# Probabilities in six buffers, scores a slot sooner, and side work of ScalarE and Pool placed anew in an attention kernel

**Profiler page.** The page is one execution under the profiler, slowest core; times in us unless marked ns, Lnnn a source line. Parts: engine busy times, 40 slices in busy tenths (PEclk is TensorE's granted clock), DMA queues, the critical chain, the costliest instruction groups (busy, mean ns, idle before and its releaser), DMA issues.

```text
span 697.3 us, 16263 instructions
## 1 busy us (share of the span) xinstructions
PE 602.0 (86%) x4808; PEld 326.0 (47%) x4808; DVE 494.3 (71%) x1245; ACT 444.7 (64%) x894; POOL 468.5 (67%) x657
## 2 busy tenths in 40 slices
PE   1458999898997999998898989899999999998851
PEld 1224455555454555555454545455555555454330
DVE  3157867787786778787687878787979887888122
ACT  2202767776757677776568677777768686767641
POOL 7421766768687576768576776767687876757642
PEclk9995999999999999999999999999999999999985
DMA  7323040404122141404112131404131212200100
GB/s 158 86 60 103 7 124 3 128 18 111 36 67 78 20 115 22 122 20 116 34 50 80 32 114 23 124 17 116 30 101 45 71 55 48 73 17 17 33 16 15
DMA packets 83914, 43.72 MB, mean 63 GB/s; under 512 B 30672, under 2 KB 83728, under 8 KB 83728
## 3 DMA queue, kind: packets, MB, share of 16 engines
q1 hardware_dynamic: 82752, 42.34, 23.3%
q10 hardware_dynamic: 1072, 0.27, 0.2%
HBM read 8.66 MB, written 4.19 MB: 18 GB/s over the span
## 4 chain that ended last, share of the span: by engine, by line
PE 41%; POOL 16%; ACT 15%; issue 11%; SPq 9%; DVE 4%; DMA 3%; ACTq 0%; POOLq 0%; DVEq 0%
PE pv_ps L402 13%; PE max_ps L427 10%; ACT probs L538 9%; POOL probs L815 7%; PE score_ps L380 6%; SPq L290 4%; DMA q_rows<-m_parts 3%; POOL ln L784 2%; ACT z L564 2%; SPq L318 2%; PE score_ps L383 2%; PE aux_ps L473 2%; PE aux_ps L462 2%; PE aux_ps L411 1%; PE score_ps L387 1%
## 5 line engine op out<-in xcount | busy, mean ns | idle before, releaser
L625 DVE TENSOR_REDUCE neg_max<-max_ps 128x1 f32<-128x352 f32 (+15 forms) x768 | 376.2, 525 | 139.8 <-PE max_ps L427 138.5
L538 ACT ACTIVATE probs<-score_ps 128x512 f32<-128x512 f32 x640 | 344.3, 605 | 88.6 <-PE score_ps L380 68.6
L815 POOL TENSOR_SCALAR_AFFINE_SELECT probs<-probs 128x512 f32<-128x512 f32 x256 | 280.1, 1107 | 152.3 <-ACT probs L538 152.0
L427 PE MATMUL max_ps<-k_max,q_rows 104*128 104x32 bf16 (+15 forms) x1024 | 244.9, 306 | 18.6 <-DVE neg_max L625 10.2
L427 PEld LDWEIGHTS max_ps<-k_max,q_rows 104*128 104x128 bf16 x1024 | 122.7, 149 | 139.8 <-DVE neg_max L625 81.8
L402 PE MATMUL pv_ps<-probs,v_ones 128*32 128x512 f32 (+3 forms) x2048 | 182.3, 452 | 6.4 <-POOL probs L815 2.9
L380 PE MATMUL score_ps<-q_rows,k_rows 107*128 107x512 bf16 x256 | 90.5, 396 | 22.3 <-ACT probs L538 17.7
L402 PEld LDWEIGHTS pv_ps<-probs,v_ones 128*32 128x32 f32 x2048 | 47.9, 110 | 73.7 <-issue 57.6
L383 PE MATMUL score_ps<-q_rows,k_rows 107*128 107x384 bf16 x256 | 77.8, 331 | 0.3 <-ACT probs L538 0.3
L564 ACT ACTIVATE z<-x,ln 128x128 f32<-128x128 f32 x64 | 26.4, 483 | 61.4 <-POOL ln L823 61.4
L384 PE MATMUL score_ps<-q_rows,k_rows 107*128 107x128 bf16 x256 | 56.1, 219 | 0.0
(11 more groups left out here) (86 smaller groups left out, 541.3 us busy)
## 6 DMA issues: line engine op xcount, KB each, us to landing
q_rows<-q SPq DMA_DIRECT2D x144, 128.0 KB
xa<-in_L_attn_x_dram SPq DMA_DIRECT2D x16, 256.0 KB, 4.6
xr<-in_L_attn_x_dram SPq DMA_DIRECT2D x64, 64.0 KB, 2.5
out_dram<-o_sb SPq DMA_DIRECT2D x64, 64.0 KB, 2.1
k_max<-kf SPq DMA_DIRECT2D x16, 144.0 KB
k_max<-kf SPq DMA_DIRECT2D x16, 108.0 KB
q_rows<-one_hot SPq DMA_DIRECT2D x3, 512.0 KB, 6.7
q_rows<-m_parts SPq DMA_DIRECT2D x96, 8.0 KB, 2.5
```

The costliest lines, as they stand in the source:

```text
L427: s = pe.matmul(max_ps[:, k % 3, n * width:n * width + width], half[:, i:8 * T:NTILE], k_max[ring][0:K_MAX, n64, PAIR * second:PAIR * seco ...
L538: act.activation(probs[kind][:, 512 * n:512 * n + 512], score_ps[:, (ring + chunk) % 3], ACT.Exp, scale=SCALE).then_inc(exp_done, 1)
L625: dve.tensor_reduce(neg_max[:, p, tiles[0]:tiles[0] + n], src, AX_X, ALU.max, negate=True).then_inc(max_done, 1)
L815: pool.affine_select(out=v, in_=v, compare_op=ALU.is_ge, fill=0.0, base=0, pattern=[[0, 4], [1, TQ], [TQ, 8]], channel_multiplier=-1).then ...
```

**Starting point.**

| | before |
|---|---|
| median of 3 runs | 699.42 us (697.46 to 699.68) |
| the profiled execution: its time | 699.03 us |
| span of its trace | 697.3 us |
| TensorE busy | 602.0 us (86%) |
| VectorE busy | 494.3 us (71%) |
| Pool busy | 468.5 us (67%) |
| ScalarE busy | 444.7 us (64%) |
| mean granted TensorE clock | 0.957 |

**Reference program.**

```python
x = x + attn(layernorm(x))          # x: 16 x 512 x 128, f32
x = x + ffn(layernorm(x))

def attn(x):                        # 16 heads of size 8, one key and one value head for all
    latent = x @ Wc_down            # 128 -> 64
    q = (latent @ Wq_up).reshape(B, T, 16, 8)
    k, v = split(latent @ Wkv_up)   # 8 and 8
    att = einsum('bthd,bsd->bhts', q, k) / sqrt(8)
    att = softmax(where(causal, att, -inf))
    return einsum('bhts,bsd->bthd', att, v).reshape(B, T, 128) @ Wc_proj

def ffn(x):
    scale = maximum(act_scale, 1e-5)
    x_int = clip(round(x / scale), -127, 127)
    return einsum('bsi,oi->bso', x_int * scale, ternary_weight - 1.0) + bias
```

**Change tried.** The scores and exponentials of a unit run three slots ahead of its products instead of two, with six buffers of probabilities. TensorE's transposes and projection of stage c in slots 3 and 4 come ahead of the last two score chunks of the slot. VectorE's sum, statistics and moments of the second layer norm come one place sooner, its clipping of z one place or two later. ScalarE copies the products behind the exponentials of slots 5 and 11 instead of ahead of those of slots 6 and 0, makes z in slots 6 and 7 in place of 6, and xn in slot 8 in place of 7 and 8. Pool does the small steps of the second normalisation ahead of the mask of slot 5, those of the first in slot 6 in place of 4, the rounding of z in slot 8 ahead of the mask in place of slot 7, and x1b in slot 9.

```diff
--- before.py
+++ after.py
@@ -40,7 +40,8 @@
 CHUNKS = 40
 UNITS = 12
 SLOTS = UNITS
-B_FROM = 10
+B_FROM = 9
+PROBS = 6
 
 
 STEPS = [(p, g, tiles) for p in range(2)
@@ -162,7 +163,7 @@
         m_parts = sb("m_parts", [128, 2, PARTS, NTILE], BF16)
 
 
-        probs = [sb(f"probs{n}", [128, w], F32) for n, w in enumerate((2048, 2048, 1024))]
+        probs = [sb(f"probs{n}", [128, (2048, 2048, 1024)[n % 3]], F32) for n in range(PROBS)]
         y_raw = sb("y_raw", [128, 2, T], F32)
         y_inv = sb("y_inv", [128, NT * H // 2], F32)
         y_t = sb("y_t", [128, NT, C], F32)
@@ -394,7 +395,7 @@
                 wait(pe, masked, b * MASKS + (4 * hq + (1, 3, 4)[kind]))
                 if kind == 0 and hq % 2 == 0:
                     wait(pe, pv_copied, b * 2 + hq // 2)
-                v, p = v_ones[ring], probs[kind][:, :]
+                v, p = v_ones[ring], probs[unit % PROBS][:, :]
                 pieces = {0: [(0, 0, 32)], 1: [(1, 0, 32), (3, 24, 32)], 2: [(2, 0, 16)]}[kind]
                 for j, at, pitch in pieces:
                     heads = p.rearrange("p (r a i) -> p r a i", r=4, i=pitch)
@@ -445,12 +446,6 @@
                         products(it - 2, rb, slot)
                     if m:
                         maxima(it - 1, rm, 4 * slot + 1)
-                    next(steps, None)
-                    if m:
-                        maxima(it - 1, rm, 4 * slot + 2)
-                    next(steps, None)
-                    if slot == 0 and c:
-                        turn_products(it, it - 3, 1, "Yb")
                     if slot == 3 and c:
                         aux_wait(it, "Yt")
                         for n in range(NT):
@@ -462,6 +457,12 @@
                             s = pe.matmul(aux_ps[:, 128 * n:128 * n + 128], yT[:, 128 * n:128 * n + 128], wp_sb[:, :],
                                           start=True, stop=True)
                         s.then_inc(aux_filled, 1)
+                    next(steps, None)
+                    if m:
+                        maxima(it - 1, rm, 4 * slot + 2)
+                    next(steps, None)
+                    if slot == 0 and c:
+                        turn_products(it, it - 3, 1, "Yb")
                     if slot == 9 and on(it, has_next):
                         wait(pe, xn_done, (it + 2) * NT)
                         aux_wait(it, "Qtr")
@@ -534,8 +535,8 @@
                     chunk = 10 * hq + 4 * kind + n
                     wait(act, score_ready, b * CHUNKS + (chunk + 1))
                     if n == 0:
-                        wait(act, pv_done, b * UNITS + (unit - 2))
-                    act.activation(probs[kind][:, 512 * n:512 * n + 512], score_ps[:, (ring + chunk) % 3],
+                        wait(act, pv_done, b * UNITS + (unit - PROBS + 1))
+                    act.activation(probs[unit % PROBS][:, 512 * n:512 * n + 512], score_ps[:, (ring + chunk) % 3],
                                    ACT.Exp, scale=SCALE).then_inc(exp_done, 1)
 
             def copy_products(b, pair):
@@ -545,30 +546,30 @@
             def turn(it, ring):
                 q, m, b, c = (on(it, s) for s in (has_q, has_m, has_b, has_c))
                 for slot in range(SLOTS):
-                    if slot == 0 and c:
-                        copy_products(it - 3, 1)
-                    if slot == 6 and b:
-                        copy_products(it - 2, 0)
                     if slot < B_FROM and b:
                         exps(it - 2, (ring - 2) % RING, UNITS - B_FROM + slot)
                     if slot >= B_FROM and m:
                         exps(it - 1, (ring - 1) % RING, slot - B_FROM)
+                    if slot == 5 and b:
+                        copy_products(it - 2, 0)
+                    if slot == 11 and b:
+                        copy_products(it - 2, 1)
                     if slot == 3 and c:
                         wait(act, aux_filled, aux_use(it, "Yt") + 1)
                         act.copy(yT[:, :], aux_ps[:, :]).then_inc(aux_free, 1)
-                    if slot == 6 and c:
+                    if slot in (6, 7) and c:
 
                         wait(act, z_rounded, it - 3)
                         wait(act, ln2_step, (it - 2) * 5)
-                        for n in range(NT):
+                        for n in ((0, 1), (2, 3))[slot - 6]:
                             act.activation(z[:, n, :], x1[:, n, :], ACT.Identity,
                                            bias=ln2[:, 3, n:n + 1], scale=ln2[:, 4, n:n + 1]).then_inc(z_done, 1)
-                    if slot in (7, 8) and on(it, has_next):
+                    if slot == 8 and on(it, has_next):
 
                         if not isinstance(it, int) or it >= 0:
                             wait(act, aux_filled, aux_use(it - 1, "Qtr") + 1)
                         wait(act, ln1_step, (it + 2) * 4)
-                        for n in ((0, 1), (2, 3))[slot - 7]:
+                        for n in range(NT):
                             act.activation(xn[:, n, :], xa[:, (ring + 1) % RING, n, :], ACT.Identity,
                                            bias=ln1[:, 3, n:n + 1], scale=ln1[:, 2, n:n + 1]).then_inc(xn_done, 1)
                     if slot == 9 and on(it, has_next):
@@ -657,18 +658,18 @@
                     if at == (1, 0) and c:
                         normalise(it - 3, 1)
 
-                    if at == (4, 3) and c:
+                    if at == (4, 2) and c:
                         wait(dve, aux_filled, aux_use(it, "Cproj") + 1)
                         wait(dve, xr_loaded, (it - 2) * 16 * N_GROUPS)
                         dve.tensor_tensor(x1[:, :, :], aux_ps[:, :].rearrange("p (n c) -> p n c", n=NT), xr[:, :, :],
                                           ALU.add).then_inc(aux_free, 1)
-                    if at == (5, 0) and c:
+                    if at == (4, 3) and c:
                         wait(dve, aux_free, aux_use(it, "Cproj") + 1)
                         apart(dve, it)
                         stats(x1, st2, range(0, 2), ln2_stats)
+                    if at == (5, 0) and c:
+                        stats(x1, st2, range(2, NT), ln2_stats)
                     if at == (5, 1) and c:
-                        stats(x1, st2, range(2, NT), ln2_stats)
-                    if at == (5, 2) and c:
                         moments(st2, mv2, it - 3, ln2_stats, ln2_aggr)
 
                     if at == (1, 3) and q:
@@ -695,13 +696,13 @@
                     if at == (8, 0) and b:
                         normalise(it - 2, 0)
 
-                    if at == (8, 2) and c:
+                    if at == (8, 3) and c:
                         wait(dve, z_rounded, it - 2)
 
                         dve.tensor_scalar(z_lo[:, :, :], z_up[:, :, :], ROUND + QB, ROUND - QB, ALU.min, ALU.max).then_inc(clipped, 1)
-                    if at == (9, 0) and c:
+                    if at == (9, 1) and c:
                         dve.tensor_scalar(z_hi[:, :, :], z_up[:, :, :], ROUND - QB, ROUND + QB, ALU.max, ALU.min).then_inc(clipped, 1)
-                    if at == (9, 2) and c:
+                    if at == (9, 3) and c:
                         wait(dve, clipped, (it - 2) * 2)
                         dve.scalar_tensor_tensor(out=xq[:, :, :].rearrange("p n c -> p (n c)"),
                                                  in0=z_lo[:, :, :].rearrange("p n c -> p (n c)"), scalar=-2.0 * ROUND,
@@ -809,7 +810,7 @@
                 hq, kind = divmod(unit, 3)
                 wait(pool, exp_done, b * CHUNKS + (10 * hq + (4, 8, 10)[kind]))
                 apart(pool, b)
-                tiles = probs[kind][:, :].rearrange("p (ra i) -> p ra i", i=16 if kind == 2 else 32)
+                tiles = probs[unit % PROBS][:, :].rearrange("p (ra i) -> p ra i", i=16 if kind == 2 else 32)
                 for at in {0: [0], 1: [0, 24], 2: [0]}[kind]:
                     v = tiles[:, :, at:at + 8]
                     pool.affine_select(out=v, in_=v, compare_op=ALU.is_ge, fill=0.0, base=0,
@@ -836,6 +837,21 @@
                         split_maxima(it, it - 2, 1)
                     if slot == 6 and m:
                         split_maxima(it, it - 1, 0)
+                    if slot == 6 and on(it, has_next):
+                        small_ln1(it + 1)
+                    if isinstance(it, int) and it == FIRST_TURN and slot == 6:
+                        pool.wait_ge(ln1_step, 4)
+                        set_up_rows()
+                        pool.wait_ge(w_loaded, 16 * N_WEIGHTS)
+                        pool.wait_ge(dve_set, 3 * RING + 4)
+                        pool.wait_ge(part_moved, 32)
+                    if slot == 5 and c:
+                        normalise2(it - 3)
+                    if slot == 8 and c:
+
+                        if not isinstance(it, int) or it > 3:
+                            wait(pool, aux_free, aux_use(it - 1, "Cffn") + 1)
+                        round_z(it - 3)
                     if slot < B_FROM and b:
```

(17 more changed lines are left out.)

**Forecast.** TensorE was taken to set the time in steady turns of 37.7 us, its idle time there mostly waits for ScalarE's exponentials. 699.4 - 18 + 6 gave about 687.5 us; predicted 688 us, range 675 to 703.

**After the run.** Change in run time: +2.9%.

The changed kernel takes 716.84 us (median of 4 runs, 715.52 to 719.63) against 698.44 us before: a ratio of 1.0291, 95% interval 1.0254 to 1.0329, so it is 2.9% slower. The profiled execution took 715.52 us, its span is 713.8 us, and TensorE's mean granted clock in it was 0.946 (0.957 before).

The account below looks back on a forecast made before the run.

Parts of the forecast that it names:

- the gain of 18 us: TensorE's score products, waiting for ScalarE's exponentials in steady turns: about 1.5 us won in each of some 12 turns, 18 us.
- ScalarE's wait of 3.8 us for the normalisation goes: ScalarE ahead of z, waiting for Pool's small steps behind the mask of slot 5: from 3.8 us to under 1.
- the projection comes another 0.5 us sooner: Second normalisation: small steps ahead of Pool's mask come about 2.1 us sooner, and the projection adds another 0.5 us.
- the move of the maxima: SyncE's moves of unit 0's maxima, landing about 331.1 against slot 9's start: about 0.5 us in each of 12 turns, 6 us.
- The rival that the prediction named: Maxima land 2 to 4 us late in most turns: 28 us lost against 18, about 709 us; slower given 0.21.
- six buffers cost nothing: Six probability buffers cost nothing and let Pool lag a slot more; TensorE's wait for Pool was 2.9 us in all.
- the ends of the program stay: Start and end of the program were left as they are in the sum, with no gain or cost.

**Why the prediction was wrong.**

The prediction was 688 us, faster; the kernel took 716.8 us, slower by 2.9%. Two terms failed: the gain of 18 us, of which 7 us came, and the cost of the moves on VectorE, which had no term at all.

**The main cause, which the prediction left out: VectorE's two clips of the rounded z and their sum cost 2.6% in the changed kernel and 0.5% in the one before.** With the three instructions taken out of both, the changed kernel took 699.1 us and the one before 692.8, and 0.75% of the 2.9% between them was left. In the traces the changed kernel won 12.9 us by it, 5.5 us in the 15 turns and 7.6 us in the last turn and the end.

Part of how they cost is shown. With the scores and exponentials a slot sooner, Pool's next mask is ready when Pool has rounded z, and follows at once; the first clip then stands beside the mask and does not end before it does. It took 1.29 us in place of 0.42 (medians), and it took 1.29 us in every kernel with the scores three slots ahead and 0.42 us in those with two, wherever z was made. A clip cut to a quarter of its columns still took 1.09 us beside a mask of 1.09 us, and 0.22 us without one. The second clip met a mask less often than before (7 of 16 times in place of 14), and still the three together grew from 2.28 to 3.03 us a sequence. The Trainium skill, "SBUF — State Buffer", section "SBUF: two separate sides", says that VectorE, in a mode with two ports or with two SBUF inputs, and GpSimd share one pair of ports as "an exclusive lock, not a bandwidth split", held for the whole instruction. The trace agrees: the quarter clip lasted as long as the mask.

What TensorE paid for it was the wait for the clipped input: 9.5 us before, 16.1 us in the changed kernel, and 7.0 us, for Pool's rounding, without the clips. Its wait for the reduced maxima hardly moved without the clips (23.4 to 22.2 us), so that the clips did not hold TensorE by way of the maxima. Nor is the added length the whole: with the three instructions cut to a quarter they took 2.36 us a sequence, about what they took before, and the changed kernel was still 2.1% slower than the one before. What part of the cost is the wait for the mask, what part their later places and their wait for Pool's rounding (12.0 us in all, 5.8 before), was not separated.

**Slots 3 to 5 lost 18.3 us in 15 turns, and that is not the clips.** They took 10.3 us a turn in place of 9.1, with the clips and without. TensorE waited there for the maxima that VectorE reduces, 16.2 us in place of 7.5. The earlier scores alone brought these slots to 9.6 us, the rest of the change alone to 9.6 as well. Slots 6 to 11 were 9 us shorter than before in the 15 turns, which hid a half of this loss, and with the clips taken out of both kernels they were 12 us shorter.

**The clock.** TensorE's granted clock was 0.936 to 0.946 in the four runs of the changed kernel, and 0.951 to 0.965 in the runs of the one before made beside the experiments. Of the 16.5 us by which the span grew, 10.1 us are TensorE's busy time. What the lower clock is worth was not separated; it is not the main cause, since without the clips the clocks were about as far apart (0.942 to 0.960 against 0.962 to 0.977) and the times were 0.75% apart.

**The prediction said that ScalarE's wait of 3.8 us for the normalisation goes, and that TensorE wins 1.5 us by it in each of 12 turns, 18 us.** The mechanism was right and the size was not. TensorE's wait for the exponentials was 17.7 us over the whole kernel before: ten waits of 14.6 us together in the 15 turns, and one of 3.1 us in the last turn. So the 18 us forecast for the turns were more than the whole wait there. As to the mechanism: ScalarE waited 61.4 us for it before and 7.1 us after, TensorE's wait for the exponentials fell from 17.7 us to nearly nothing, and slots 6 and 7 of a quiet turn went from 8.2 to 6.9 us, 1.3 us for the 1.5 forecast. But the mean over 15 turns fell only from 8.0 to 7.5 us, 7 us in all. In four turns of the changed kernel TensorE's clock fell there. The windows view has a stretch just ahead of such a fall, that fall, and another (us, busy and count of each engine, then the granted clock):

```profile
410.80:415.00 4.20, 2.92 (x25) 1.11 (x24) 4.00 (x15) 2.41 (x5) 3.31 (x5) 1.00 0.53 156
415.60:422.40 6.80, 6.80 (x40) 4.01 (x40) 2.56 (x7) 3.04 (x6) 5.00 (x12) 0.50 0.44 129
292.70:299.50 6.80, 6.80 (x40) 4.07 (x39) 2.56 (x7) 3.04 (x6) 5.11 (x12) 0.50 0.48 139
```

At 0.50 (1.2 GHz) slots 6 and 7 took 10.1 us with 6.8 us of half clock and 8.4 us with 3.4, against 6.9: 9.2 us over the four turns. Ahead of the fall TensorE was busy for 2.92 of 4.20 us, standing still for VectorE. The Trainium skill, "TensorE: Matmul & The Clock Gate", section "What's actually happening", says that the clock is throttled by default and that activity releases it; this fits, though most turns with the same standstill kept their clock. In the kernel before the clock fell in the same slots of four turns and cost nothing: slots 6 and 7 took 8.2 us with and without it, and TensorE's wait for ScalarE is missing in these turns: the half-clock time lay where it waited anyway.

**The prediction said that the projection comes another 0.5 us sooner, and put no cost beside it.** This step failed too. The transposes and projection ahead of the last score chunks, and VectorE's sum, statistics and moments a place earlier, lengthened slots 3 to 5. Putting these back shortened them from 10.3 to 9.6 us a turn, and with the clips out the kernel was 8.8 us (1.3%) faster for it. With the clips in it was 0.9%: slots 8 to 10 grew from 8.9 to 10.3 us a turn, where TensorE waited for the moved maxima (15.2 us in place of 4.9 in these slots) and VectorE for the rounding (24.6 us in all in place of 12.0). Which of the moved tasks costs was not separated. The chain of work that ended last passes in slots 4 and 5 of the changed kernel from TensorE's projection (aux_ps) through VectorE's sum (x), statistics (st) and maxima (start, us, what):

```profile
448.78 0.89 PE aux_ps L457 x8
...
450.68 0.68 DVE x L664
...
451.84 0.48 DVE st L608 x2
452.32 0.56 DVE neg_max L626
```

The prediction had priced what an earlier result brings to its readers and not what it costs on VectorE, which reduces maxima in every slot and in these the widest of the first half.

**The prediction said that the move of the maxima, now asked for a slot sooner, costs 0.5 us in each of 12 turns, 6 us.** TensorE waited 12.1 us for it in place of 4.6, 7.5 us more, but the likeness to 6 is luck. In slots 8 to 10 of the 15 turns the wait grew by 1.6 us only (3.3 to 4.9). Of the rest, 3.9 us lie ahead of the first sequence's products, with one wait of 5.2 us there, and 2.0 us in the last turn. The landings took 2.3 us in the median. The rival that the prediction named, that this move comes 2 to 4 us late in most turns and makes the kernel slower, is not what happened here. It becomes the largest wait once the rest is gone: 21.6 us with the projection put back and the clips out.

**The prediction said that six buffers cost nothing and that the ends of the program stay.** TensorE's wait for Pool fell from 2.9 to 0.9 us, as said, and it is the lead that does it: with six buffers and the new places of the side work, but the scores two slots ahead, that wait was 17.5 us. But the added lead of one slot is also what put the first clip beside a mask: six buffers and the earlier scores alone, on the kernel before, took 710.9 us (ratio 1.0141); the rest of the change without the earlier scores took 708.6 us (1.0114). And the ends grew by 2.4 us at the start and 1.4 us in the last turn and the end.

What stays open: how much of the time the clock makes in each kernel, why the earlier scores alone lengthen slots 3 to 5 by 0.5 us a turn, and why putting z, the rounding and the clips back at their places of before, with the scores still sooner, made the kernel slower still (730.7 us, ratio 1.0425). Its trace shows where: TensorE waited 10.3 us for the reduced maxima in slots 8 to 10, in place of 0.9, and stood at half clock for 51.2 us in the 15 turns, in place of 27.3.

**What to carry to other kernels.**

When one engine is given a lead, look at what its consumers will then run beside: a wait that disappears can put two instructions side by side which the wait kept apart. Here VectorE's clips were cheap where Pool was idle, and a short one cost as much as the mask it met. Before moving such a task, look at what it waits for, too: the cost of the clips was more than their added length. A side task moved "sooner" in an engine's order is paid for by what stands behind it, so price it on the engine that does it, in the slot where it lands, and not only for its readers.

**What was not expected of the hardware.**

A clip of 128 columns took 1.09 us beside a mask of Pool and 0.22 us alone; one of 512 columns 1.29 and 0.42 us. VectorE's statistics did not show this: the 67 instructions of them that lay wholly beside a mask in the changed kernel took 0.28 us each (median), and the 21 beside no mask 0.27 us. And 3.4 us at half clock cost TensorE nothing where it waited anyway, 1.5 us where it did not.
